# Nine one-hot columns of the next sort in a round of visits, and a ring of three buffers

## The edit

A round now carries nine columns instead of eight (one in each of seven half visits, two in the eighth). 44 such rounds and a short one with the remaining four columns take the place of 50, so that a sort takes 55 rounds instead of 60, and six rounds of visits alone follow the fold instead of one. The buffers of e_to_slot and e_to_tile go round in a ring of three instead of four, and ScalarE's slot of the first sort is one in three.

```diff
-        self.to_slot = sb("to_slot", [P, ring, per, 2, P], F16)
+        self.to_slot = sb("to_slot", [P, max(ring, 4 // per), per, 2, P], F16)
...
-ACT_SLOT = 3
-R_RING = 4
+ACT_SLOT = 2
+R_RING = 3
+PER_ROUND = 3 * R_RING
...
-SPREAD_ROUNDS = CC // (UNIT * RING)
+SPREAD_ROUNDS = CC // PER_ROUND
+SPREAD_REST = CC - SPREAD_ROUNDS * PER_ROUND
...
-SORT_ROUNDS = COUNT_ROUNDS + 1 + MERGE_ROUNDS + SPREAD_ROUNDS
+SORT_ROUNDS = COUNT_ROUNDS + 1 + MERGE_ROUNDS + SPREAD_ROUNDS + (SPREAD_REST > 0)
...
-    a = loop(a, SPREAD_ROUNDS, lambda u, q, g: steps.spread(ch, u * UNIT + g, 1, (q * UNIT + g) % R_RING))
+
+    def spread(u, q, g):
+        step = q * UNIT + g
+        for j in range(step * PER_ROUND // (UNIT * RING), (step + 1) * PER_ROUND // (UNIT * RING)):
+            steps.spread(ch, ((u - q) >> 2) * PER_ROUND + j, 1, j % R_RING)
+
+    def rest(u, q, g):
+        j = q * UNIT + g
+        if j < SPREAD_REST:
+            steps.spread(ch, SPREAD_ROUNDS * PER_ROUND + j, 1, j % R_RING)
+    a = loop(a, SPREAD_ROUNDS, spread)
+    if SPREAD_REST:
+        a = loop(a, 1, rest)
...
-            with act.Fori(0, CC // R_RING) as i:
+            with act.Fori(0, len(range(ACT_SLOT, CC, R_RING))) as i:
...
-            act.wait_ge(R.helpers[ACT_SLOT], CC + R_RING)
+            act.wait_ge(R.helpers[ACT_SLOT], len(range(ACT_SLOT, CC, R_RING)) * R_RING + R_RING)
```

More of the change, by code:

```diff
@@ L848 @@
 assert RING * BINS_COUNTED % MASKS == 0 and RING * BINS_MERGED % MASKS == 0
-ACT_SLOT = 3
-R_RING = 4
+ACT_SLOT = 2
+R_RING = 3
+PER_ROUND = 3 * R_RING
 COUNT_ROUNDS = -(-NBLK // (BINS_COUNTED * RING))
 MERGE_ROUNDS = -(-NBLK // (BINS_MERGED * RING))
-SPREAD_ROUNDS = CC // (UNIT * RING)
+SPREAD_ROUNDS = CC // PER_ROUND
+SPREAD_REST = CC - SPREAD_ROUNDS * PER_ROUND
 NCH = 2 * CHUNKS
-SORT_ROUNDS = COUNT_ROUNDS + 1 + MERGE_ROUNDS + SPREAD_ROUNDS
-assert CC == SPREAD_ROUNDS * UNIT * RING and SORT_ROUNDS < ROUNDS and RING == 4
+SORT_ROUNDS = COUNT_ROUNDS + 1 + MERGE_ROUNDS + SPREAD_ROUNDS + (SPREAD_REST > 0)
+assert PER_ROUND % R_RING == 0 and SORT_ROUNDS < ROUNDS and RING == 4
 def beside(eng, first, unit, steps, ch):
```

## The program it belongs to

```python
src, dst = edge_index                      # 100000 edges, 6250 nodes, 256 features
def conv(x, W, b, src, dst):
    xl = x @ W.T + b
    agg = segment_sum(xl[src], dst)        # sum of the sources' rows, by target
    cnt = segment_sum(ones, dst)
    return agg / maximum(cnt, 1)
input_in  = conv(hidden, W_in,  b_in,  src, dst)
input_out = conv(hidden, W_out, b_out, dst, src)
```

## The kernel as it stood

| | before |
|---|---|
| median of 3 runs | 3712.26 us |
| lowest, highest | 3708.16, 3717.02 us |
| the profiled execution's own time | 3711.03 us |
| its span in the profile | 3709.3 us |
| PE, DVE, ACT, POOL busy | 76%, 68%, 47%, 55% of the span |
| granted TensorE clock, mean | 0.903 of full speed |

### Profiler output for the unedited kernel

How to read it: one execution, slowest core, us unless ns; L and a number is a source line. 1 busy time by engine, 2 the same in 40 slices (tenths; PEclk the granted TensorE clock), 3 DMA queues, 4 the chain that set the end, 5 groups by cost and what they waited for, 6 DMA issues and landing times. The chain is left out here.

```text
span 3709.3 us, 81214 instructions
## 1 busy us (share of the span) xinstructions
PE 2808.6 (76%) x14287; PEld 1788.4 (48%) x14288; DVE 2518.1 (68%) x6554; ACT 1748.0 (47%) x4026; POOL 2052.8 (55%) x1999
## 2 busy tenths in 40 slices
PE   3558987777777777777777776777759999279984
PEld 3312114444434443434443435665547778179984
DVE  5379997888877888877888873333326774954442
ACT  1104554555553555554555555555553333146662
POOL 1020005677775677775677767666663330458884
PEclk9769998999998999998999998888959996579997
DMA  6100005677765677765677768888875553324445
GB/s 208 43 9 0 0 0 154 176 201 200 201 187 148 170 200 200 200 191 152 173 201 201 201 185 252 280 259 269 272 218 164 168 168 105 102 53 74 75 72 113
DMA packets 219149, 579.18 MB, mean 156 GB/s; under 512 B 36485, under 2 KB 80211, under 8 KB 218448
## 3 DMA queue, kind: packets, MB, share of 16 engines
q0 software_dynamic: 148192, 446.07, 45.4%
q1 hardware_dynamic: 56496, 90.64, 7.5%
q10 hardware_dynamic: 14400, 41.79, 3.0%
HBM read 512.21 MB, written 72.51 MB: 158 GB/s over the span
## 5 line engine op out<-in xcount | busy, mean ns | idle before, releaser
L950 POOL DMA_INDIRECT rows<-split_rows,other x1568 | 1549.5, 988 | 1013.4 <-issue 404.3
L958 ACT ACTIVATE apart<-ramp,minus 128x128 f32<-128x128 f32 x1952 | 677.1, 394 | 949.8 <-PE gps L988 928.5
L986 PE MATMUL gps<-rows,hot 128*128 x1952 | 653.9, 352 | 484.7 <-SPq L934 237.6
L712 PE MATMUL e_pp<-e_to_tile,e_to_slot 125*128 125x488 f16 x3200 | 841.3, 376 | 25.2 <-DVE e_to_tile L637 11.1
L986 PEld LDWEIGHTS gps<-rows,hot 128*128 128x128 f32 x1952 | 395.1, 202 | 855.0 <-issue 849.8
L973 DVE TENSOR_TENSOR acc<-acc,gps 128x258 f32 x976 | 413.0, 423 | 573.2 <-PE gps L988 543.2
L630 DVE SCALAR_TENSOR_TENSOR e_to_slot<-ramp,e_colsum,e_parts 125x256 f16<-125x256 f16 x1600 | 756.7, 479 | 2.4 <-DVE e_before L620 1.9
L988 PE MATMUL gps<-rows,hot 128*128 x1952 | 559.9, 302 | 0.0
L637 DVE TENSOR_SCALAR e_to_tile<-ramp,e_before 125x488 f16<-125x488 f16 x1500 | 541.9, 361 | 0.0
L962 ACT ACTIVATE hot<-apart,g_one 128x256 fp32r<-128x256 f32 x976 | 496.2, 508 | 31.6
L712 PEld LDWEIGHTS e_pp<-e_to_tile,e_to_slot 125*128 125x128 f16 x3200 | 213.6, 98 | 391.0 <-DVE e_to_tile L637 248.0
(11 more groups left out here) (347 smaller groups left out, 4575.9 us busy)
## 6 DMA issues: line engine op xcount, KB each, us to landing
rows<-split_rows,other POOLq DMA_INDIRECT x1568
pre_rows<-bpre ACTq DMA_DIRECT2D x49, 512.0 KB, 4.6
upre<-pre_rows SPq DMA_DIRECT2D x49, 512.0 KB, 3.7
split_rows<-both SPq DMA_DIRECT2D x49, 257.0 KB, 3.3
bparts<-split_rows ACTq DMA_DIRECT2D x49, 257.0 KB, 6.5
uparts<-split_rows SPq DMA_DIRECT2D x49, 257.0 KB, 3.7
raw<-in_w_dram SPq DMA_DIRECT2D x16, 512.0 KB, 4.7
x_rows<-acc SPq DMA_DIRECT2D x49, 128.0 KB, 1.7
```

The costliest lines, as they stand in the source:

```text
L712: last = self.nc.tensor.matmul(R.pp[q][:, 0:R.tiles], R.to_slot[0:m, k, j, q, :], R.to_tile[0:m, k, j, :], start=False, stop=False)
L950: nc.gpsimd.indirect_dma_start(out=self.rows[:, at:at + SPLIT].bitcast(F32), out_offset=None, in_=A.split_dram[:, :], in_offset=bass.Indir ...
L958: last = nc.scalar.activation(self.apart[:, q % 2, g, :], T.ramp32[:, :], ACT.Square, bias=self.minus[:, ch % 2, bass.ds(t, 1)])
L986: nc.tensor.matmul(self.ps[:, q % 2, 0:ACOLS], w, self.rows[:, bass.ds(at + g * SPLIT, ACOLS)], start=g == 0, stop=False)
```

## Measured

About level: a run takes 0.3% less time than it did.

| | before | after |
|---|---|---|
| median, 20 runs each | 3716.24 us | 3703.83 us |
| lowest, highest | 3701.01, 3727.45 us | 3688.82, 3713.64 us |
| the profiled execution's own time, its span | 3711.03, 3709.3 us | 3699.48, 3697.5 us |
| granted TensorE clock, mean of the profiled execution | 0.903 | 0.887 |

The ratio of after to before is 0.997, with a 95% interval of 0.9959 to 0.9981: the kernel became 7 to 15 us faster, where 23 were forecast.

A forecast was written before the change was run, and what follows sets the result against it. The prediction took DVE to bound the first sort and GpSimd's gathers the later sorts' rounds with columns. It summed 8 us (first sort) and 15 us (three ends) to 23 us less, about 3690 us, range 3670 to 3716 us.

The forecast's parts named there:

- the first sort: First sort, alone and set by DVE: three columns take 1.69 us, about 9 us less over 400 columns, counted as 8 us.
- ScalarE's two steps: First sort: ScalarE's 1.4 us plus handshakes must fit into the 1.69 us of three columns.
- the ninth column: Later sorts' rounds with columns: costs DVE 0.65 us against 1.2 us of waiting a round, so GpSimd's pace should hold.
- The way to the slower side: Later sorts: coupled DVE and PE cannot absorb the ninth column; half of 86 us, less gains, about 3732 us; slower 0.13.
- 5 us at each of three ends: Ends of the three later sorts: 55 us for what now takes 60 us, 15 us less in all.
- a ready list: After each later sort's fold: remaining rounds follow at GpSimd's pace, next list ready; fold still halts GpSimd about 6 us.

## Afterwards

### Why the prediction was half right: the first sort gained, the later sorts did not

**The main cause.** The kernel gained 12.4 us between the medians (ratio 0.997, 0.9959 to 0.9981, so 7 to 15 us), where 23 were forecast, and the runs find the gain in the first sort, which runs alone and is bound by VectorE: it has no idle time there. With ScalarE building one in three of the e_to_tile instead of one in four, its 400 columns take 230.0 us instead of 237.7 us. With the first sort changed alone the kernel took 3702.09 us beside 3712.48 us (ratio 0.997, 0.9955 to 0.9986); with the later sorts changed alone 3716.16 us (ratio 1.0013, 0.9997 to 1.0029). What is left between 7.7 and 12.4 us no run assigns to a stage; the last chunk alone, which is the same in all these kernels, scatters from 528.8 to 549.4 us.

**Right: the first sort.** The prediction split the 2.34 us of four columns into builds of e_to_slot and e_to_tile and put three columns at 1.69 us, so 8 us less in all. Measured: 1.70 us and 7.7 us. ScalarE's two steps, which the prediction asked to fit beside, take 1.40 us of the 1.70.

**Right: the ninth column is absorbed, almost.** The prediction let VectorE take the ninth column out of its idle time, so that GpSimd's gathers keep the pace. The rounds with columns went from 8.35 to 8.39 us in the second sort, so 45 of them cost 1.8 us more than 45 rounds of before would, where the column itself was put at 0.65 us a round. The way to the slower side that the prediction named did not come.

**Wrong: 5 us at each of three ends.** Behind the last columns of a sort stands the fold, in which VectorE and TensorE make the list for the next chunk's gathers while the visits (the sums over gathered rows) halt. The prediction kept that halt, but let the visits that are left follow at GpSimd's pace with the next list ready: "I estimate 55 us for what now takes 60 us". This is the step that failed: 15 us were booked, and with the later sorts changed alone the kernel did not get faster (3716.16 us beside 3712.48 us).

Part of it is the size of the estimate. From the last add before the fold to the end of the chunk the second sort took 57.7 us, where the kernel before takes 18.6 us and five rounds of 8.35 us, 60.4. A halt of 12 us and 32 gathers at 1.26 us come to 52 us, so that 55 us leave some 3 us from the last gather to the last add; 6 us passed there (1096.54 to 1102.52). For the end of a gather's row is not the arrival of its data. SyncE, which passes the arrival on to TensorE, waits for this gather's DMA for 1.8 us (its queue's waits, 1098.6 to 1100.9: engine line waited for, us in total, times, longest us), and TensorE starts on that unit only at 1100.73, after waiting 2.19 us for it:

```profile
SPq L948 <- DMA rows<-split_rows,other: 1.8, 1, 1.8
```

(The Trainium skill, page "Perfetto Trace Analysis", section "DMA Instruction — SWDGE (GPSIMD)", says that such a row ends with the writing of the descriptors, not with the data's arrival; the trace agrees, with 4.2 us from the row's end to the first matmul on the rows.) Of the 2.7 us that were left (57.7 against 60.4), the rounds with columns took back 1.8 us.

The other part is the third end, which the prediction counted like the other two. There the next gathers stand in another block, which starts after the last visit, so that an early list is of no use: GpSimd stood idle for 12.75 us before the change, and for 5.67 us in the fold and 8.88 us at the chunk's end after it. The first of the next gathers came 3.4 us after the last add instead of 1.0 us; what sets those 2.4 us was not tried. The first two chunks became 2.2 us shorter each and the third 3.0 us longer. In all, three chunks went from 1673.4 to 1672.0 us.

**Why an earlier list buys nothing.** At the first two ends the change moves GpSimd's idle time more than it takes it away: at the second sort 7.39 us at the chunk's end became 6.42 us in the fold, five rounds earlier. For the fold stops the visits, the four units of buffer fill, and GpSimd waits, wherever the fold stands. And the kernel before already had the next chunk's first gather out 5.6 us ahead of the chunk's last add (5.7 us after). Over a whole chunk GpSimd's idle time even grew, from 161.8, 166.3 and 170.4 us to 167.1, 169.7 and 181.0 us, while its gathers took 6 to 8 us less; why they did isn't shown. The prediction saw that the fold would still idle GpSimd, but counted a ready list as a gain beside it.

The test: with the fold cut into four parts between visits, the three chunks take 1662.4 us when the sort ends with the chunk and 1662.7 us when it ends early. With the halt they took 1673.4 and 1672.0 us, and between 1667.8 and 1675.2 us in all five kernels that have it. So the early end is worth nothing that shows, and the halt some 9 to 11 us. The stretches from the last add before the fold to the chunk's last add say the same of the halt: 9.1 and 10.8 us less over the three ends. For the whole time, the kernel before with its fold cut took 3704.54 us beside 3712.48 us (ratio 0.997, 0.9956 to 0.9984); for the changed kernel the whole times don't resolve it (3701.9 us, ratio 0.9963, 0.9944 to 0.9982), and the stages rest on one profile of each kernel. One thing stays open: with the fold cut, the early end also shortened GpSimd's gap at the second sort, from 7.63 to 2.67 us, and the three chunks were no shorter for it, so that GpSimd's gap alone doesn't set their sum.

**Not the clock.** In the rounds of visits alone the granted clock is 0.50 (1.2 GHz), where it was 1.00 with columns beside them. With matmuls of zeros added there, it is 1.00, and from the last add before the fold to the chunk's last add it takes 57.2 us instead of 57.7, the kernel 3703.98 us beside 3717.21 us (ratio 0.9973, that of the change): the visits keep GpSimd's pace at either level.

### What to carry to other kernels

Where one engine's issue rate paces a stage, count that engine's idle time over the whole cycle before and after; a reordering that moved the gap brought nothing here, though another engine's work ended some 40 us earlier in the chunk. Look at each end by itself: one of the three could not use the early list at all. The stage that runs alone with one engine never idle gave the surest term: shift one in three of its steps instead of one in four to an engine with room, and compare the two engines' cycles first. An issue row's end isn't the arrival of its data; take that from the wait of the first reader.

### What the runs showed of the hardware that was not expected

TensorE at half the clock cost at most half a microsecond over the rounds of visits alone (57.7 us against 57.2 at full clock): in 45 us of them the visits' first matmul of a tile takes 498 ns on average instead of 335 ns with the clock at 1.00, and GpSimd's gathers go out at the same pace (37 and 36 of them in the stretch, 952 ns each in both).

```profile
L1000 PE MATMUL gps<-rows,hot 128*128 x46 | 22.9, 498 | 18.0 <-SPq L948 11.9 <-DVE acc L987 3.5 <-ACT hot L976 1.5
```

```profile
L1000 PE MATMUL gps<-rows,hot 128*128 x46 | 14.6, 335 | 9.4 <-SPq L948 7.1 <-issue 1.6 <-ACT hot L976 0.8
```

The first row is of the changed kernel, the second with the matmuls of zeros; the idle time before them, 18.0 and 9.4 us, shows that half the clock still leaves room.
